# A gated scan on one core: the last step's y is added to x before its h, its z and a are made in halves, and its stores leave from two queues

## The edit

- `project_y` of the last step (63) moves from step 63 to step 62, ahead of `ph` of step 62 and so ahead of `py` of step 62; `y_place` gives the waits this new order.
- ScalarE casts that y to f32 (`widen_y`), VectorE turns it back alone (`turn_back_y`), and GpSimd adds x to it as it did for other steps (`add_x(LAST)`).
- In the last step `pz`, z, 1-z and a are made in halves of 256 tokens. ScalarE also makes a copy of z times h's unscale factor, so that the scan gives h unscaled; its start value is unscaled ahead (`start_last`).
- VectorE's addition of y to h (`hy`) of the two halves is left out; the turned h is added to what `out` holds, x plus y.
- Both halves are stored by SyncE and ScalarE, two issues each.

```diff
+        def y_place(k):
+            return 2 * LAST - 1 - k if k >= LAST - 1 else k
...
# SyncE
-            sp.wait_ge(out_ready, LAST)
-            sp.wait_ge(out_half_ready[0], 1)
-            store_last(sp, 0, range(QUADS))
-            sp.wait_ge(out_half_ready[1], 1)
-            store_last(sp, 1, range(QUADS // 2))
+            sp.wait_ge(out_ready, LAST + 1)
+            for half in range(len(HALVES)):
+                sp.wait_ge(out_half_ready[half], 1)
+                store_last(sp, half, range(QUADS // 2))
...
# GpSimd
+            def gate_half(s, half):
+                tokens = half_tokens(half)
+                pool.wait_ge(one_minus_z_half_ready, half + 1)
+                nc.gpsimd.tensor_scalar(a[:, s % GATE_SLOTS, tokens], a[:, s % GATE_SLOTS, tokens], 1.0, A_EPS,
+                                        ALU.mult, ALU.add).then_inc(a_half_ready, 1)
...
-                if s == LAST:
-                    for k in backs(s)[:-1]:
-                        add_x(k)
-                    blocks = half_blocks(0)
-                    pool.wait_ge(half_turned_back, 1)
-                    nc.gpsimd.tensor_tensor(columns(s % EB, out_of(G - 1), blocks), columns(s % EB, out_of(G - 1), blocks),
-                                            columns(s % EB, again_of(G - 1), blocks), ALU.add).then_inc(out_half_ready[0], 1)
+            add_x(LAST)
+            gate_half(LAST, 0)
+            add_x(LAST - 1)
+            gate_half(LAST, 1)
+            blocks = half_blocks(0)
+            pool.wait_ge(out_ready, LAST)
+            pool.wait_ge(half_turned_back, 1)
+            nc.gpsimd.tensor_tensor(columns(EB - 1, out_of(G - 1), blocks), columns(EB - 1, out_of(G - 1), blocks),
+                                    in_blocks(hy[:, 0])[:, blocks], ALU.add).then_inc(out_half_ready[0], 1)
...
# ScalarE
+            def widen_y(k):
+                act.wait_ge(y_biased_ready, y_place(k) + 1)
+                act.wait_ge(turned_back, k - 1)
+                nc.scalar.activation(hy[:, k % 2], y_biased[:, k % 2], ACT.Copy).then_inc(y_wide_ready, 1)
+
+            def gate_half(s, half):
+                tokens = half_tokens(half)
+                act.wait_ge(pz_half_done, half + 1)
+                act.wait_ge(b_ready, s - GATE_SLOTS + 2)
+                nc.scalar.activation(z[:, s % GATE_SLOTS, tokens], flat(pz[:, (s + half) % 2, HALVES[half]]), ACT.Sigmoid,
+                                     scale=unscale[:, 0, s % EB:s % EB + 1], bias=cols[:, s % EB:s % EB + 1]).then_inc(z_half_ready, 1)
+                act.wait_ge(z_half_ready, half + 1)
+                act.wait_ge(h_ready, s - GATE_SLOTS + 1)
+                nc.scalar.activation(a[:, s % GATE_SLOTS, tokens], z[:, s % GATE_SLOTS, tokens], ACT.Identity, scale=-1.0,
+                                     bias=1.0).then_inc(one_minus_z_half_ready, 1)
+                nc.scalar.activation(z[:, (s + 1) % GATE_SLOTS, tokens], z[:, s % GATE_SLOTS, tokens], ACT.Copy,
+                                     scale=unscale[:, 1, s % EB:s % EB + 1]).then_inc(z_scaled_ready, 1)
...
+                if s == LAST - 1:
+                    scale_y(LAST)
+                    bias_y(LAST)
+                    widen_y(LAST)
                 for k in backs(s):
                     scale_y(k)
                     bias_y(k)
-            act.wait_ge(out_ready, LAST)
-            act.wait_ge(out_half_ready[1], 1)
-            store_last(act, 1, range(QUADS // 2, QUADS))
+            gate_half(LAST, 0)
+            gate_half(LAST, 1)
+            act.wait_ge(out_ready, LAST + 1)
+            for half in range(len(HALVES)):
+                act.wait_ge(out_half_ready[half], 1)
+                store_last(act, half, range(QUADS // 2, QUADS))
...
# VectorE
+            def start_last(s):
+                eb = s % EB
+                v.tensor_scalar(h_start[:], scan_from(s), unscale[:, 1, eb:eb + 1], None, ALU.mult).then_inc(h_start_ready, 1)
+
+            def turn_back_y(k):
+                dve.wait_ge(y_wide_ready, 1)
+                v.transpose(columns(k % EB, out_of(k // EB)), in_blocks(hy[:, k % 2])).then_inc(turned_back, 1)
+
             def last_step(s):
...
-                    v.scalar_tensor_tensor(b_of(s + half, tiles), b_of(s + half, tiles),
-                                           bh_scaled[:, eb:eb + 1], z[:, s % GATE_SLOTS, tokens],
-                                           ALU.add, ALU.mult).then_inc(b_half_ready, 1)
+                    dve.wait_ge(z_scaled_ready, half + 1)
+                    v.scalar_tensor_tensor(b_of(s + half, tiles), b_of(s + half, tiles), bh_scaled[:, eb:eb + 1],
+                                           z[:, (s + 1) % GATE_SLOTS, tokens], ALU.add, ALU.mult).then_inc(b_half_ready, 1)
+                    dve.wait_ge(a_half_ready, half + 1)
...
                     dve.wait_ge(h_half_ready, half + 1)
-                    dve.wait_ge(y_biased_ready, s + 1)
-                    v.scalar_tensor_tensor(hy[:, s % 2, tokens], h_of(s)[:, tokens], unscale[:, 1, eb:eb + 1],
-                                           y_biased[:, s % 2, tokens], ALU.mult, ALU.add).then_inc(hy_half_ready, 1)
-                    dve.wait_ge(hy_half_ready, half + 1)
-                    v.transpose(columns(eb, out_of(g), half_blocks(half)),
-                                in_blocks(hy[:, s % 2, tokens])).then_inc(half_turned_back, 1)
+                    v.transpose(in_blocks(hy[:, 0])[:, blocks], in_blocks(h_of(s)[:, tokens])).then_inc(half_turned_back, 1)
...
-                wait_again(dve, g)
-                v.tensor_tensor(columns(eb, out_of(g), half_blocks(1)), columns(eb, out_of(g), half_blocks(1)),
-                                columns(eb, again_of(g), half_blocks(1)), ALU.add).then_inc(out_half_ready[1], 1)
+                dve.wait_ge(out_ready, s)
+                v.tensor_tensor(columns(eb, out_of(g), blocks), columns(eb, out_of(g), blocks),
+                                in_blocks(hy[:, 0])[:, blocks], ALU.add).then_inc(out_half_ready[1], 1)
...
                 gate(s)
                 scan(s)
+                if s == LAST - 1:
+                    start_last(LAST)
+                    turn_back_y(LAST)
...
# TensorE
             def last_step(s):
                 g, eb = s // EB, s % EB
+                for half, tiles in enumerate(HALVES):
+                    pe.wait_ge(z_ready, s + half - 1)
+                    project_hi(pz[:, (s + half) % 2, tiles], 0, eb, g % 2, tiles)
+                    project_lo(pz[:, (s + half) % 2, tiles], 0, eb, g % 2, tiles).then_inc(pz_half_done, 1)
...
-                if s == LAST:
-                    for k in backs(s):
-                        project_y(k)
-                    last_step(s)
-                    continue
+                if s == LAST - 1:
+                    project_y(LAST)
```

More of the change, by code:

```diff
@@ L159, in gated_scan_kernel @@
         hy = sb("hy", [P, 2, GT], F32)
+        h_start = sb("h_start", [P, 1], F32)
         out_sb = sb("out_sb", [P, 2, BLOCKS, P], F32)
@@ L236, in gated_scan_kernel @@
         out_ready = sem("out_ready")
+        y_wide_ready = sem("y_wide_ready")
+        h_start_ready = sem("h_start_ready")
+        pz_half_done = sem("pz_half_done")
+        z_half_ready = sem("z_half_ready")
+        z_scaled_ready = sem("z_scaled_ready")
+        one_minus_z_half_ready = sem("one_minus_z_half_ready")
+        a_half_ready = sem("a_half_ready")
         ph_half_done = sem("ph_half_done")
@@ L240, in gated_scan_kernel @@
         h_half_ready = sem("h_half_ready")
-        hy_half_ready = sem("hy_half_ready")
         half_turned_back = sem("half_turned_back")
@@ L310, in w_rows, with half_tokens @@
             return (wz_in, wh_in)[w].rearrange("(i b e) d -> i e b d", i=QUADS, b=EB)[quad]
+        def half_tokens(half):
+            return slice(HALVES[half].start * P, HALVES[half].stop * P)
         def half_blocks(half):
@@ L506, in add_x @@
                     wait_again(pool, g)
-                pool.wait_ge(turned_back, k + 1)
+                pool.wait_ge(turned_back, y_place(k) + 1)
                 nc.gpsimd.tensor_tensor(columns(eb, out_of(g)), columns(eb, out_of(g)), columns(eb, again_of(g)),
@@ L543, in _ @@
             gate(2)
-            for s in range(EB - 1, STEPS):
+            for s in range(EB - 1, LAST):
                 gate(s)
@@ L627, in scale_y @@
             def scale_y(k):
-                act.wait_ge(py_done, k + 1)
+                act.wait_ge(py_done, y_place(k) + 1)
                 nc.scalar.activation(y_bf[:, k % 2], flat(py[:, k % 2]), ACT.Copy, scale=s_product[:]).then_inc(y_ready, 1)
             def bias_y(k):
-                act.wait_ge(y_ready, k + 1)
+                act.wait_ge(y_ready, y_place(k) + 1)
                 if k >= 2:
@@ L851, in add_y @@
                 dve.wait_ge(h_ready, k + 1)
-                dve.wait_ge(y_biased_ready, k + 1)
+                dve.wait_ge(y_biased_ready, y_place(k) + 1)
```

(27 more changed lines are left out.)

## What the kernel has to compute

```python
xn = _layernorm(x, axis=-1)
# gated scan along the tokens of each batch
z = sigmoid(einsum('btd,ed->bte', xn, Wz) + bz)
h_tilde = einsum('btd,ed->bte', xn, Wh) + bh
# h_t = (1 - z_t + 1e-8) * h_(t-1) + z_t * h_tilde_t
h = _parallel_scan_affine(log(1.0 - z + 1e-08), z * h_tilde)
# y: xn as bf16, scaled and cast to fp8, times the fp8 kernel, as bf16 plus bias
y = fp8_gemm_optimized(xn.astype(bf16), input_scale, kernel, kernel_scale).astype(bf16) + bias
return x + h + y
```

## The kernel as it stood

| | before |
|---|---|
| time, median of 3 | 412.57 us (412.42 to 412.88) |
| the profiled execution: time, span | 413.24 us, 411.4 us |
| granted TensorE clock, mean of the span | 0.996 |
| busy: TensorE, VectorE, ScalarE, GpSimd | 97%, 82%, 81%, 64% |
| share of TensorE in the chain that ended last | 90% |
| GpSimd's addition of x (L508), 128x512, mean on the page | 1551 ns |
| the same, 3 of them in 393.1 to 411.4 us | 1263 ns |
| 404.0 to 411.4 us: busy time of TensorE, VectorE, ScalarE, GpSimd | 0.00, 2.56, 0.00, 0.72 us |

### Its profile

The page is one execution under the profiler, slowest core; times in us unless marked ns, Lnnn a source line. Parts: engine busy times, 40 slices in busy tenths (PEclk is TensorE's granted clock), DMA queues, the critical chain, the costliest instruction groups (busy, mean ns, idle before and its releaser), DMA issues.

```text
span 411.4 us, 6590 instructions
## 1 busy us (share of the span) xinstructions
PE 400.0 (97%) x1950; PEld 190.2 (46%) x1950; DVE 338.8 (82%) x510; ACT 332.9 (81%) x544; POOL 262.5 (64%) x396
## 2 busy tenths in 40 slices
PE   8989999999999999999999999999999999999991
PEld 7744444444444444444444444444444444444441
DVE  5878899998878878888787887788878889998664
ACT  4987877887788788788778899988897899998561
POOL 5675687687766666576566666667656658555532
PEclk9999999999999999999999999999999999999998
DMA  7885337849997989999898999997989999998744
GB/s 233 223 263 154 72 56 200 164 136 197 202 245 140 242 154 206 191 200 223 161 243 146 207 241 213 229 208 188 199 208 197 260 158 207 249 192 175 153 102 102
DMA packets 174260, 77.54 MB, mean 188 GB/s; under 512 B 98956, under 2 KB 165004, under 8 KB 174220
## 3 DMA queue, kind: packets, MB, share of 16 engines
q1 hardware_dynamic: 173388, 76.44, 88.5%
q10 hardware_dynamic: 832, 0.66, 0.6%
HBM read 36.18 MB, written 16.78 MB: 129 GB/s over the span
## 4 chain that ended last, share of the span: by engine, by line
PE 90%; SPq 3%; POOL 2%; DVE 1%; issue 1%; DMA 1%; ACT 0%; DVEq 0%; POOLq 0%
PE py L1028 13%; PE pz L1016 13%; PE pz L1011 13%; PE ph L1011 13%; PE ph L1010 13%; PE pz L1010 13%; PE ph L1016 13%; SPq L331 2%; DMA w_natural<-in_L_attn_Wh_dram 1%; SPq L327 1%; POOL w_natural L493 1%; POOL a L513 0%; DVE h_first L877 0%; POOL n_lo L488 0%; DVE hy L882 0%
## 5 line engine op out<-in xcount | busy, mean ns | idle before, releaser
L513 POOL TENSOR_SCALAR a<-a 128x512 f32<-128x512 f32 x64 | 42.7, 667 | 90.7 <-ACT a L649 84.6
L1011 PE MATMUL ph<-x_hi,w_lo 128*128 128x512 f16 (+1 forms) x256 | 95.8, 376 | 0.0
L1010 PE MATMUL ph<-x_hi,w_hi 128*128 128x512 f16 (+1 forms) x256 | 95.8, 376 | 0.0
L1010 PE MATMUL pz<-x_hi,w_hi 128*128 128x512 f16 x252 | 95.5, 379 | 0.0
L1011 PE MATMUL pz<-x_hi,w_lo 128*128 128x512 f16 x252 | 95.5, 379 | 0.0
L508 POOL TENSOR_TENSOR out_sb<-out_sb,x_again 128x512 f32<-128x512 f32 x56 | 86.6, 1551 | 13.5 <-DMA x_again<-in_L_attn_x_dram 7.5
L644 ACT ACTIVATE z<-pz,cols,unscale 128x512 f32<-128x512 f32 x64 | 49.6, 775 | 48.2 <-PE pz L1016 48.2
L792 DVE TENSOR_TENSOR n_lo<-xn,n_hi 128x512 f16<-128x512 f32 x58 | 43.2, 747 | 33.1 <-ACT n_hi L584 33.1
L1016 PE MATMUL ph<-x_lo,w_hi 128*128 128x512 f16 (+1 forms) x264 | 66.1, 373 | 0.0
L1016 PE MATMUL pz<-x_lo,w_hi 128*128 128x512 f16 (+1 forms) x260 | 65.9, 376 | 0.0
L1028 PE MATMUL py<-x_q,kq 128*128 128x512 bf16 x256 | 64.1, 379 | 0.0
(11 more groups left out here) (99 smaller groups left out, 518.5 us busy)
## 6 DMA issues: line engine op xcount, KB each, us to landing
x_ring<-in_L_attn_x_dram SPq DMA_DIRECT2D x14, 1024.0 KB, 8.3
x_again<-in_L_attn_x_dram SPq DMA_DIRECT2D x56, 256.0 KB, 5.3
out_dram<-out_sb SPq DMA_DIRECT2D x56, 256.0 KB, 4.9
x_ring<-in_L_attn_x_dram SPq DMA_DIRECT2D x16, 256.0 KB, 4.3
out_dram<-x_ring SPq DMA_DIRECT2D x4, 256.0 KB, 4.1
out_dram<-out_sb SPq DMA_DIRECT2D x6, 128.0 KB, 2.5
w_natural<-in_L_attn_Wz_dram SPq DMA_DIRECT2D x4, 128.0 KB, 3.3
w_natural<-in_L_attn_Wh_dram SPq DMA_DIRECT2D x4, 128.0 KB, 3.8
```

The source lines that it names most:

```text
L1010: pe.matmul(dst, w_hi[:, w, kb, cut], x_hi[:, slot, tiles, kb], start=(kb == 0), stop=False)
L1011: pe.matmul(dst, w_lo[:, w, kb, cut], x_hi[:, slot, tiles, kb], start=False, stop=False)
```

## Expected

The prediction took the kernel's end as bound by VectorE's two halves in sequence, then the draining stores. From 412.57 us it took off 0.9 us, between 0.55 (start) and 1.0 (issue), giving 411.67 us, range 411.1 to 412.4 us.

## On the chip

About level: a run takes 0.16% less time than it did.

| | before | after |
|---|---|---|
| time, median of 16 runs each | 412.65 us | 411.87 us |
| ratio, 95% interval | | 0.9984 (0.9977 to 0.9991) |
| span of the profiled execution | 411.4 us | 410.1 us |
| the same, from the sigmoid of step 62 to the end | 17.91 us | 17.28 us |

The kernel became 0.16% faster, 0.78 us between the medians. The spans differ by 1.3 us, but only half of that belongs to the change. In the first 34 us, which the change does not touch, the execution after gained 0.68 us, and it kept just this lead until step 62, whose sigmoid starts at 393.49 us before and 392.82 us after. All that follows therefore counts from that sigmoid, the last point where both programs still do the same. There the end comes 17.91 - 17.28 = 0.63 us sooner. The spans are given to 0.1 us, so each such end is good to 0.05 us and a difference of two ends to 0.1 us.

What follows compares the result with a forecast made beforehand.

Steps and rivals of the forecast that it cites:

- TensorE does the same amount, and the first half starts when it did: Last step: TensorE's total is unchanged, so ph's first half still comes at about 401.7 us; no gain from that start.
- Without the two additions of y, VectorE turns half 0 back 0.5 us and ends half 1 1.0 us sooner: VectorE's path in the last step: two additions of 0.49 us each leave; last addition ends near 405.7, not 406.70 us.
- GpSimd just fits two additions and two half gates in, so the stores of half 0 begin 0.55 us sooner: GpSimd, 400 to 403.5 us: two 1.3 us additions and two half gates fit; stores begin near 404.4, not 404.95 us.
- The sum: The prediction's reckoning of GpSimd's work between 400 and 403.5 us: two 1.3 us additions and two half gates.
- The last issue ends 1.05 us sooner: Last stores, with two queues: their issue ends about 1.05 us sooner, near 406.9 us.
- The drain takes a part back: Final stores: 1 MB must still pass; end gains 1.0 us following the issue, 0.55 us following the start; 0.9 us taken.
- the 0.2% to which it gave 0.36: Whole kernel: the case that the time stays within 0.2% of before, chance 0.36.
- the 0.55 for a larger gain: Whole kernel: the case that the change makes it faster, beyond the within-0.2% case, chance 0.55.
- The account of the gain: Kernel's end: VectorE's path loses two y additions, about 1.0 us; two queues let the last issue end 1.05 us sooner.
- The way to the other side, 413.5 us, by a late a and by colliding issues: Last step: a comes later than ph, VectorE waits twice, four more issues collide, costing over 1.0 us; slower, chance 0.09.

## Afterwards

### Why the time fell by 0.16% and not by what VectorE saved

**The cause.** The gain comes from how the stores leave, and hardly from the work that the change takes off VectorE. The kernel before with only its stores moved to two queues, each on its own half of the partitions, ended 0.47 us sooner, of the 0.63 us of the whole change (one trace each, both counted from the sigmoid of step 62, whose start both programs share); the times, 0.9981 and 0.9984 of before, do not tell the two apart. The whole change with its stores put back ended 0.36 us later than before in its trace. What limits the end is that 1 MB must leave after half 0, the first 256 tokens of the last step, is ready (half 1 is the other 256): without the stores of half 0, the change was worth 17.27 - 16.40 = 0.87 us, close to the 0.92 us that VectorE finishes sooner; with them, beside the better stores, it was worth about 0.16 us, close to the 0.17 us by which half 0 is ready sooner. When GpSimd was given less to do, so that half 0 was ready another 0.22 us sooner, with half 1 unchanged, the end moved 0.27 us.

**Why the stores leave faster: in part open.** The output tile is stored by quarters of 32 partitions, each half in four stores. Before, SyncE's queue stores half 0 alone, one quarter after the other, and the rate is 173 GB/s from 406.0 to 407.2 us. ScalarE's queue moves its first data at 408.0 us, and then both together move 187 GB/s until 408.8 us and 264 GB/s after it (stretch, length, busy time of the engines, granted clock, DMA share, GB/s):

```profile
406.00:407.20 1.20, 0.00 (x0) 0.00 (x0) 0.67 (x2) 0.00 (x0) 0.00 (x0) 1.00 0.93 173
407.20:408.00 0.80, 0.00 (x0) 0.00 (x0) 0.00 (x0) 0.00 (x0) 0.00 (x0) 1.00 1.02 266
408.00:408.80 0.80, 0.00 (x0) 0.00 (x0) 0.00 (x0) 0.00 (x0) 0.00 (x0) 0.67 0.96 187
408.80:410.40 1.60, 0.00 (x0) 0.00 (x0) 0.00 (x0) 0.00 (x0) 0.00 (x0) 0.50 1.03 264
```

The change gives one queue the first 64 partitions and the other the last 64 for both halves, and the rate is 220 GB/s or more from 0.6 us after the first byte until the last 0.4 us. The 1.05 MB leaves in 4.2 us in place of 4.9 us. That the place counts, and not only how many stores each queue has, was seen with six stores on one queue and two on the other: when both read the last 64 partitions they moved 171 GB/s together, and when they traded quarters so that they mostly read different halves, 297 GB/s, and the end came 0.69 us sooner.

It is not shown that one half of the partitions is the limit, and two stretches speak against it. From 407.2 to 408.0 us before, SyncE's queue alone moved 266 GB/s; a store is 272 packets, and 496 of the 544 of the first two quarters had started by then, so nearly all of it came from the last 64 partitions. With the quarters traded it alone moved 231 GB/s from 409.2 to 409.8 us, when only stores of the last 64 partitions were left:

```profile
409.20:409.80 0.60, 0.00 (x0) 0.00 (x0) 0.00 (x0) 0.00 (x0) 0.00 (x0) 0.50 1.04 231
```

Two queues at the same quarter, rather than in the same half, are a rival that no run separates: in the slow stretch of 171 GB/s both were for the most part at the last quarter. In the kernel before they met only briefly: by 408.4 us, halfway through its stretch of 187 GB/s, SyncE's queue had started 1081 of the 1088 packets of half 0. Why the first two stores of a lone queue are slow also stays open.

The Trainium skill, on its page "SBUF — State Buffer", section "Door 1: The DMA port swizzle", says that partitions 0 to 31 and 0 to 63 reach the same 8 of 16 DMA ports, and 64 to 127 the other 8. The slow rates here, 169 to 187 GB/s, lie near its 189 to 196 GB/s for such transfers, but the 231 and 266 GB/s of one queue lie above them; the measurement decides. The same page, in the section "Can I just issue two DMAs to hit both halves?", says that two transfers, one on each half, bring only 6% more. Here two queues on different halves moved 297 GB/s: 1.7 times the 169 to 173 GB/s of one queue in its slow stretch, but 1.1 to 1.3 times the 266 and 231 GB/s of its fast ones, so that the factor depends on the stretch that is taken.

**The steps of the prediction, one by one.**

- *TensorE does the same amount, and the first half starts when it did.* Right: 8.30 us after the sigmoid of step 62, 8.32 us before. The last wait there turned from a, which GpSimd makes, to ph, which TensorE makes.
- *Without the two additions of y, VectorE turns half 0 back 0.5 us and ends half 1 1.0 us sooner.* Right in kind and nearly in size: the turn of half 0 comes 0.47 us sooner, the end of half 1 0.92 us sooner. Some 0.07 us went to the scan, which starts 0.10 us behind b in place of 0.03 us.
- *GpSimd just fits two additions and two half gates in, so the stores of half 0 begin 0.55 us sooner.* This step failed: they begin 0.17 us sooner. The sum took 1.3 us for each addition; the first took 1.68 us, while VectorE added y to h beside it (399.09 to 399.80 us), and the second 1.26 us. GpSimd then finished the a of half 1 at 403.25 us, 0.3 us after half 0 was turned back. With the second addition cut to a sixteenth of its blocks, GpSimd waited for half 0, and half 0 was ready another 0.22 us sooner.
- *The last issue ends 1.05 us sooner.* Nearly: 0.90 us (13.63 in place of 14.53 us after that sigmoid). But it does not set the end: the end followed the last issue by 3.38 us before, by 3.65 us with the change, and by 2.43 us with the change and the old stores.
- *The drain takes a part back: between 0.55 us, if the end follows the start, and 1.0 us, if it follows the issue; 0.9 us taken.* The measure was 0.63 us in the traces and 0.78 us between the medians. The end follows the start of half 0 and the rate. The prediction leaned to the issue, and so its gain was too large; the measured 0.16% lies within the 0.2% to which it gave 0.36, less than the 0.55 for a larger gain. That 411.87 us came so near to the forecast 411.67 us is in part luck: the start gave 0.17 of 0.55 us, and the higher rate of the even split made up for most of the rest.
- *The account of the gain.* The prediction put the 1.0 us on VectorE as the source and the second queue as a condition. It is the other way round: the new stores alone gave 0.47 us, and the shorter VectorE path with the old stores lost 0.36 us. In that run the second half joined the drain while the first queue worked on the same quarters; trading the quarters of the second half between the queues turned the loss into a gain of 0.33 us.
- *The way to the other side, 413.5 us, by a late a and by colliding issues.* It did not come: a was ready 0.30 us ahead of the first scan and 0.18 us ahead of the second. Nor are there four more issues: eight before, six and two, and eight after, four and four.

The Trainium skill, on the page "SBUF — State Buffer", section "Who interferes with whom", says that a VectorE instruction with two inputs in SBUF contends with a GpSimd instruction that reads SBUF. The addition of 1.68 us, beside VectorE's addition of y to h, agrees with it; no run here took that VectorE instruction away.

### What to carry to other kernels

At a tail in which the last output drains, look at the rate of the stores slice by slice before counting what an engine saves: if data leaves without a gap from the first half to the end, the start of the first half and the rate count, and work saved behind that start is hidden. Try two queues with disjoint halves of the partitions for the whole drain, which here took 0.47 us off the end, and do not let both queues work on the same pieces at the same time. An engine that is off the path, as GpSimd was, can hold back the first store when the change gives it more to do just then.

### What the runs showed of the hardware that was not expected

- Stores of 32 partitions with 512-byte pieces left at very different rates from the same place. One queue alone moved 169 to 173 GB/s with its first two stores. With later ones it moved 231 and 266 GB/s from the last 64 partitions, and 279 GB/s from the first 64 (409.8 to 410.6 us of the change with the old stores, 441 of 459 packets). Two queues at the same quarter for the most part moved 171 GB/s, two that mostly read different halves 297 GB/s. What sets the lower rate was not separated.
- Issuing itself became slow while the stores were slow: with the old stores and the shorter VectorE path, six issues took 4.54 us where the queues met in the same quarters, one of them 1.37 us, and 3.66 us with the quarters traded, from the same start.
